# Attention step in a new order: q behind the third transposes, k behind the global values, q, k and V in two banks

### Which function is being tuned?

```python
h = x * rsqrt(mean(x * x, -1) + EPS) * norm_w
q, k, v = proj(w_q), proj(w_k), proj(w_v)                 # (B, 16, 512, 64)
ll = where(tril, einsum('bhnqd,bhnkd->bhnqk', qw, kw) * scale, NEG)     # 128 local keys
_, idx = top_k(scores, 32)
lg = where(idx <= pos, einsum('bhsd,bhgd->bhsg', q, kg) * scale, NEG)   # 32 global keys
attn = softmax(concatenate([ll, lg], -1), -1)
o = a_loc @ vw + attn[..., 128:] @ vg
s = xn + o @ w_out
# the layer, xn = layernorm(x):
x = x + s * silu(ffn(xn))
```

### What does the change do?

TensorE's order in a step. The letters in brackets name the step: before, own, after it.

| before | own first scores, third transposes (before), local values (before), own second scores, global values (before), q and k (after), own first transposes, output, V (after), own second transposes |
|---|---|
| **changed** | own first scores, third transposes (before), q (after), own second scores, local values (before), global values (before), k (after), own first transposes, output, V (after), own second transposes |

q, k and V now alternate between two banks (`xb`); the second and third transposes go to the other two (`ob`), which they share with values and output. ScalarE copies V's second half; VectorE copies both halves of the first transposes. The end of a batch (gating, residual) is no longer spread over the next batch's four steps but done in its first one, in another form with two more VectorE operations. The probabilities of the global keys get a semaphore of their own. Six of a batch's eight gathers are issued in the first step and two in the second (before: three, three, two).

```diff
-            turn_banks = ((sx[0], sy[0]), xb, xb)
+            turn_banks = ((sx[0], sy[0]), ob, ob)
@@ project
-                        if m == 0:
-                            wait_turned(pe, 2, i - 1)
-                        elif m in (2, 3):
-                            wait(pe, o_evac, 2 * i - 5 + m)
...
-                        elif m == 5 and beside_output:
-                            pe.wait_ge(out_read, b * 1)
-                        elif m == 5:
-                            pe.wait_ge(a_evac, i * USES + 4)
-                        o = project_bank(m, beside_output)
+                        if m == 1:
+                            wait(pe, v_evac, i)
+                        else:
+                            wait(pe, a_evac, i * TAKEN + max(m - 1, 0))
+                        o = xb[m % 2]
@@ turn
                     elif k == 1:
-                        pe.wait_ge(a_evac, (i + 1) * USES + 2)
+                        wait(pe, o_evac, 2 * i)
+                        if g == 0:
+                            wait(pe, out_read, b * 1)
@@ tensor: step
                     if before_it:
                         turn(*before_it, 2)
-                        values_local(*before_it)
+                    if after_it:
+                        project(*after_it, (0, 1))
                     scores(b, g, 1)
                     if before_it:
+                        values_local(*before_it)
                         values_global(*before_it)
                     if after_it:
-                        project(*after_it, (0, 1, 2, 3))
+                        project(*after_it, (2, 3))
...
                     if after_it:
-                        project(*after_it, (4, 5), beside)
+                        project(*after_it, (4, 5))
@@ vector: step
                     mask_scores(b, g, 0)
                     mask_scores(b, g, 1)
...
+                    if after_it:
+                        take(*after_it, (0, 1))
                     invert(b, g, 0)
                     mask_scores(b, g, 2)
                     invert(b, g, 1)
                     mask_scores(b, g, 3)
                     if after_it:
-                        take(*after_it, (0, 1, 2))
+                        take(*after_it, (2,))
                     invert(b, g, 2)
                     if after_it:
                         take(*after_it, (3,))
+                    else:
+                        invert(b, g, 3)
+                    for h in range(2):
+                        save_turned(b, g, 0, h)
                     if after_it:
-                        turned_high(b, g, 0)
-                    for part in parts[1]:
-                        finish(b - 1, part)
-                    invert(b, g, 3)
...
+                        invert(b, g, 3)
                     if beside:
-                        finish(b - 1, "s")
+                        experts_sum(b - 1)
+                        gate(b - 1)
+                        gated_sum(b - 1)
+                        gated_output(b - 1)
                     if after_it:
-                        take(*after_it, (4, 5), beside)
+                        take(*after_it, (4,))
+                    if beside:
+                        finish(b - 1)
@@ scalar: step
                     exps(b, g, 0)
-                    exps(b, g, 1)
...
+                    for w in (1, 2):
+                        exps(b, g, w)
                     if before_it:
                         for f in range(2):
                             save_values(*before_it, f)
-                    exps(b, g, 2)
                     exps(b, g, 3)
-                    save_turned(b, g, 0, 0)
                     if g == 0 and not first:
                         tanh_part(b - 1)
+                    if not (last and g == G - 1):
+                        save_v(b if g < G - 1 else b + 1, (g + 1) % G)
@@ gpsimd: step
-                    gather(b, picks[3 * g:3 * g + 3])
+                    first_pick = (0, 6, 8, 8, 8) if b else (0, 3, 6, 8, 8)
+                    gather(b, picks[first_pick[g]:first_pick[g + 1]])
```

More of the change, by code:

```diff
@@ L1173, in stage3 @@
             last_bank = (sx[0], sy[0])
-            USES = 6
+            USES, TAKEN = 6, 5
             RUNS = ((0, 1), (2,), (W - 1, W))
-            turn_banks = ((sx[0], sy[0]), xb, xb)
+            turn_banks = ((sx[0], sy[0]), ob, ob)
             def banks_of(i, k):
@@ L1186, in stage3 @@
             sx_read, sy_read = sem("sx_read"), sem("sy_read")
-            exp_done, rec_ready, prob_ready = (sem(n) for n in ("exp_done", "rec_ready", "prob_ready"))
+            exp_done, rec_ready, prob_ready, probg_ready = (sem(n) for n in
+                ("exp_done", "rec_ready", "prob_ready", "probg_ready"))
+            v_evac = sem("v_evac")
             turn_done = [[sem(f"turn{k}_done{h}") for h in range(2)] for k in range(len(RUNS))]
@@ L1193, in stage3 @@
             vg_saved, e2_ready, wc = sem("vg_saved"), sem("e2_ready"), sem("wc")
-            g_added, silu_ready = sem("g_added"), sem("silu_ready")
+            g_added = sem("g_added")
             prod_ready, lastc = sem("prod_ready"), sem("lastc")
@@ L1211, in turned_from @@
                 return banks_of(i, k)[h][:, 0:len(RUNS[k]) * HG * HP].rearrange("p (m q) -> p m q", q=HP)
[L1213 to L1217, removed]
             block = s3.enter_context(nc.Block())
@@ L1246, in _, with project @@
             def _(pe):
-                def project(b, g, some, beside_output=False):
+                def project(b, g, some):
                     i = b * G + g
@@ L1281, in scores @@
                     if v == 0:
-                        pe.wait_ge(a_evac, i * USES + 4)
+                        pe.wait_ge(a_evac, i * TAKEN + 4)
                         pe.wait_ge(kg_ready, i + 1)
@@ L1309, in values_local @@
                     if some[0] == 0:
-                        pe.wait_ge(a_evac, B * G * USES if i == B * G - 1 else (i + 2) * USES)
-                        if g == 0:
-                            wait(pe, out_read, b * 1)
+                        pe.wait_ge(a_evac, (i + 1) * TAKEN)
+                        pe.wait_ge(v_evac, i + 1)
                         wait(pe, o_evac, i * 2)
+                        if i < B * G - 1:
+                            wait_turned(pe, 2, i + 1)
                     for w in some:
@@ L1335, in turn @@
                     i = b * G + g
-                    if i == B * G - 1:
-                        wait_turned(pe, (k - 1) % len(RUNS), i if k == 0 else i + 1)
+                    if k == 0 and i == B * G - 1:
+                        pe.wait_ge(a_evac, (i + 1) * TAKEN)
+                        pe.wait_ge(v_evac, i + 1)
                     elif k == 0:
                         pe.wait_ge(sy_read, i * W + 3)
+                    elif k == 1 and i == B * G - 1:
+                        wait_turned(pe, 0, i + 1)
                     elif k == 1:
-                        pe.wait_ge(a_evac, (i + 1) * USES + 2)
+                        wait(pe, o_evac, 2 * i)
+                        if g == 0:
+                            wait(pe, out_read, b * 1)
                     else:
@@ L1347, in turn @@
                             pe.wait_ge(prob_ready, i * W + u + 1)
+                        else:
+                            pe.wait_ge(probg_ready, i * W + W)
                         settle(pe)
@@ L1364, in output @@
                         pe.wait_ge(o_evac, b * (2 * G) + 2 * G)
-                        pe.wait_ge(a_evac, ((b + 1) * G + 1) * USES + 3)
                     for w in some:
@@ L1393, in step @@
                     after_it = None if last and g == G - 1 else (b if g < G - 1 else b + 1, (g + 1) % G)
-                    beside = g == 0 and not first
                     scores(b, g, 0)
@@ L1410, in step @@
                         last_output(1, range(G - 1))
-                    if beside:
+                    if g == 0 and not first:
                         output(b - 1, range(W))
                     if after_it:
-                        project(*after_it, (4, 5), beside)
+                        project(*after_it, (4, 5))
                     turn(b, g, 1)
@@ L1435, in _, with save_turned @@
             def _(dve):
-                def turned_high(b, g, k):
-                    dve.wait_ge(turn_done[k][1], b * G + g + 1)
-                    dve.tensor_copy(turned_to(k, 1), turned_from(b * G + g, k, 1)).then_inc(turn_evac[k][1], 1)
+                def save_turned(b, g, k, h):
+                    dve.wait_ge(turn_done[k][h], b * G + g + 1)
+                    dve.tensor_copy(turned_to(k, h), turned_from(b * G + g, k, h)).then_inc(turn_evac[k][h], 1)
                 def mask_scores(b, g, w):
@@ L1456, in invert, with take @@
                     dve.wait_ge(exp_done, n + 1)
-                    wait(dve, prob_ready, n - 1)
+                    wait(dve, probg_ready, n - 1)
                     dve.reciprocal(rec[w % 2][:], ssum[w % 2][:]).then_inc(rec_ready, 1)
```

(74 more changed lines are left out.)

### What did one profiled run look like?

How to read it: one execution, slowest core, us unless ns; L and a number is a source line. 1 busy time by engine, 2 the same in 40 slices (tenths; PEclk the granted TensorE clock), 3 DMA queues, 4 the chain that set the end, 5 groups by cost and what they waited for, 6 DMA issues and landing times.

```text
span 727.2 us, 21377 instructions
## 1 busy us (share of the span) xinstructions
PE 702.6 (97%) x7746; PEld 594.2 (82%) x7746; DVE 496.4 (68%) x2091; ACT 419.1 (58%) x1457; POOL 442.1 (61%) x602
## 2 busy tenths in 40 slices
PE   4999999999999999899999999999999999999996
PEld 3889998898999999677878877877887887878875
DVE  5986677654444453678588588588588588588684
ACT  3233333234434333688598598588589589588582
POOL 4685555644424250388678588587487587597572
PEclk9999999999999999999999999999999999999999
DMA  8940000002153410100001001001001001010011
GB/s 188 281 155 30 23 26 27 30 30 72 55 147 95 145 34 19 35 24 9 13 14 39 13 14 38 13 14 38 14 13 38 13 17 35 13 31 22 12 35 30
DMA packets 44615, 34.41 MB, mean 47 GB/s; under 512 B 4704, under 2 KB 39520, under 8 KB 44512
## 3 DMA queue, kind: packets, MB, share of 16 engines
q1 hardware_dynamic: 39552, 23.48, 11.5%
q0 software_dynamic: 4096, 8.40, 3.8%
q10 hardware_dynamic: 864, 1.18, 0.6%
HBM read 20.98 MB, written 12.06 MB: 45 GB/s over the span
## 4 chain that ended last, share of the span: by engine, by line
PE 55%; DVE 2%; ACT 1%; issue 0%; DVEq 0%
PE bank L1319 8%; PE bank L183 7%; PE bank L1356 7%; PE bank L1369 7%; PE bank L184 6%; PE bank L185 6%; PE bank L1300 5%; PE bank L1329 5%; PE bank L1294 4%; ACT ex L1601 1%; PE bank L1383 1%; DVE late L1486 1%; DVE qT L1467 0%; DVE kT L1469 0%; DVE sm L1449 0%
## 5 line engine op out<-in xcount | busy, mean ns | idle before, releaser
L1601 ACT ACTIVATE ex<-sm,nmx 128x160 f32<-128x160 f32 x512 | 211.7, 425 | 3.9 <-DVE nmx L1449 2.8
L1677 POOL TENSOR_TENSOR prob<-ex,rec 128x512 f32<-128x512 f32 x128 | 132.9, 1038 | 92.5 <-DVE rec L1458 92.4
L1449 DVE CUSTOM_DVE_ANT_0 sm<-bank,maskb 128x160 f32<-128x160 f32 x512 | 133.2, 321 | 30.5 <-PE bank L1300 14.8
L1611 ACT ACTIVATE pT<-bank 128x512 f32<-128x512 f32 (+1 forms) x158 | 73.9, 508 | 98.3 <-PE bank L1356 98.2
L1601 ACT ACTIVATION_READ_ACCUMULATOR ex<-sm,nmx 128x1 f32 x512 | 101.3, 198 | 0.0
L657 ACT ACTIVATE sil<-bank 128x512 f32<-128x512 f32 x64 | 38.3, 598 | 103.2 <-PE bank L185 102.5
L341 POOL DMA_INDIRECT xg_dram<-xn_all,dest_all x64 | 64.8, 1013 | 29.8 <-issue 17.4
L1686 POOL DMA_INDIRECT g_st<-eo_dram,gd x64 | 62.6, 978 | 20.9 <-issue 13.4
L698 PEld LDWEIGHTS bank<-wsd,acts 128*128 128x128 f32 x512 | 67.1, 192 | 6.6 <-DVE acts L521 1.6
L521 DVE TENSOR_TENSOR acts<-sil,bank 128x512 f32<-128x512 f32 x64 | 43.9, 687 | 41.0 <-PE bank L185 33.6
L698 PE MATMUL bank<-wsd,acts 128*128 128x128 f32 x512 | 68.0, 276 | 0.4 <-DVE acts L521 0.4
(11 more groups left out here) (235 smaller groups left out, 1728.6 us busy)
## 6 DMA issues: line engine op xcount, KB each, us to landing
xg_dram<-zeros SPq DMA_DIRECT2D x1, 2560.0 KB, 10.8
xgr<-xg_dram SPq DMA_DIRECT2D x8, 320.0 KB, 3.6
eo_dram<-late SPq DMA_DIRECT2D x8, 320.0 KB, 2.8
wge<-in_L_ffn_rg SPq DMA_DIRECT2D x8, 256.0 KB, 3.7
wue<-in_L_ffn_ru SPq DMA_DIRECT2D x8, 256.0 KB, 4.6
wde<-in_L_ffn_rd SPq DMA_DIRECT2D x8, 256.0 KB, 2.8
xn_all<-in_L_attn_x SPq DMA_DIRECT2D x8, 128.0 KB, 3.8
xg_dram<-xn_all,dest_all POOLq DMA_INDIRECT x64
```

What stands on the lines that cost most here:

```text
L1449: t = dve.tensor_tensor_reduce(out=sm[w % 2][:, c0 + c, :], in0=o[:, c * KEYS:(c + 1) * KEYS], in1=maskb[:, w, :], scale=-1.0, scalar=BIG, ...
L1601: t = act.activation(ex[w % 2][:, c, :], sm[w % 2][:, c, :], ACT.Exp, bias=nmx[w % 2][:, c:c + 1], scale=-1.0, accum_out=ssum[w % 2][:, c: ...
L1611: act.activation(turned_to(k, h), turned_from(b * G + g, k, h), ACT.Copy).then_inc(turn_evac[k][h], 1)
L1677: t = pool.tensor_tensor(dst[:, w, :, :], ex[w % 2][:, :, k0:k1], rec[w % 2][:].unsqueeze(2).to_broadcast([P, HG, k1 - k0]), ALU.mult)
```

### What were the times without the change?

| | |
|---|---|
| time, median of 3 | 728.18 us (728.08 to 728.94) |
| profiled execution: its own time | 728.96 us |
| profiled execution: span | 727.2 us |
| PE busy | 702.6 us (97%) |
| PEld busy | 594.2 us (82%) |
| DVE busy | 496.4 us (68%) |
| ACT busy | 419.1 us (58%) |
| POOL busy | 442.1 us (61%) |

### What was expected?

The prediction took TensorE to bound the attention steps. From 728.2 us it took 2 for the output-bank waits, added 2.5 for the divided projection and 3 for mask waits: 731.7 us; likeliest 731.5, range 726.5 to 737.

### Faster or slower?

Slower: a run takes 1.6% more time than it did.

| | before | after |
|---|---|---|
| time, median | 728.24 us (728.08 to 728.94, 4 runs) | 740.72 us (739.17 to 741.14, 4 runs) |
| ratio | | 1.0163 (95% interval 1.015 to 1.0177) |
| span of the profiled execution | 727.2 us | 737.4 us |
| PE busy | 702.6 us (97%) | 707.1 us (96%) |
| DVE / ACT / POOL busy | 496.4 / 419.1 / 442.1 us | 509.3 / 422.3 / 446.3 us |

The changed kernel is 12.5 us slower. The profiled execution is its fastest one (739.17 us).

A forecast was written before the change was run, and what follows sets the result against it.

The forecast's parts named there:

- TensorE sets the time; no matmul is removed: Attention steps: TensorE busy 349.39 of 350 us, so only joints and waits can give time back; no matmul, transpose or column removed.
- One more change of work, 0.08 us a step, 2.5 us in all: Projection of q and k, split into two runs: entry about 0.11 us, part perhaps returned by neighbouring values; 2.5 us added.
- the neighbours: Local and global values, made adjacent on TensorE: may return part of the 0.11 us entry cost, leaving 0.08 us per step.
- Wait for the masks at the second scores, 0.1 us a step, 3 us: Second scores: TensorE arrives at 534.69 us, VectorE's mask ends at 534.76; with the semaphore a new wait, 3 us over 31.
- Wait for the output bank, -2 us: V's second half after the output product: 0.28 us wait for VectorE's read removed in each of seven batches; nothing replaces it.
- The two extra gating operations: VectorE, per batch: they hide behind 7.4 us of output product.
- The strongest way to the other side: Neighbouring value products save a whole joint, q exactly fills time up to masks: 725.5 us; faster by over 0.2%, chance 0.2.

### Why the prediction had the direction right and the size wrong

The prediction said 731.5 us, 726.5 to 737; measured were 740.7, against 728.2 before. It had the mechanisms of an ordinary step (one of the 20 behind batch 0 that hold no output product and have a step behind them), and missed the size of one of them and the first and last steps.

**Main cause.** The largest part of the 12.5 us is that the projections q and k are no longer one run of four products on a TensorE that was full already, but two runs of two, so that each step enters and leaves them once more. With the mask of the second window cut to half its columns, which takes the wait for the masks away, the changed kernel's ordinary step still took 11.51 us against 11.33 before, 0.18 us more. For the 30 steps behind step 0 and ahead of the last one, an estimate from it is 30 x 0.185 = 5.5 us (the averages are 11.513 and 11.328). That a divided run costs this much without any wait was shown the other way round: the kernel before, with half of the first transposes put between q and k and nothing else changed, went from 727.8 to 738.4 us, 0.35 us a step, of which 0.21 were the projections' and 0.14 the transposes'. The next parts are a wait for VectorE's masks, 3.8 us, and what batch 0 and the last step cost beyond that, 5.0 us; 2.4 us come back behind the output products.

**TensorE sets the time; no matmul is removed.** Right: both traces have 7746 matmuls, and from 350 to 700 us TensorE is listed as busy for 99% in both.

**One more change of work, 0.08 us a step, 2.5 us in all.** This step failed: the mechanism is there, and its size was 0.18 us a step, 5.5 us. The prediction priced the entry alone (0.11 us: first product 0.80, the next 0.69) and took part of it back because local and global values became neighbours. Two things were wrong. The exit costs about as much: of the 1.59 us of a pair, 0.80 and 0.69 are its products and 0.10 is left before the next work starts. And the neighbours gave next to nothing back: local values took 1.92 us on average before and 1.90 after, and global values 1.06 in both.

The entry can be seen in the weight loads. Before, at the border from the global values to q, they start at 537.19, 537.30 and then every 0.23 us:

```profile
537.19 0.19 PEld L183 LDWEIGHTS bank<-hTs,wq 128*128 128x128 f32 x1 [0.76 <-issue]
537.30 0.19 PEld L184 LDWEIGHTS bank<-hTs,wq 128*128 128x128 f32 x1
537.53 0.19 PEld L185 LDWEIGHTS bank<-hTs,wq 128*128 128x128 f32 x1
```

The first load stands beside its own matmul (537.20) and not ahead of it, and the second follows it 0.11 us later; inside the run each load starts with the matmul before it. The Trainium skill, page "TensorE: Matmul & The Clock Gate", section "LDWEIGHTS (loading the stationary operand)", gives a load the number of columns over 1.2 in nanoseconds, an estimate of 107 ns for 128 columns. The 0.11 us between the starts of the first two loads agree with it, while the trace lists each load with a length of 0.19 us. Why the first load is not hidden there was not tested, nor what the 0.10 us of the exit are.

**Wait for the masks at the second scores, 0.1 us a step, 3 us.** Right in kind, and in size partly by luck. It was 0.11 us in an ordinary step and 0.22 in one with an output product, which the prediction had not told apart. With the second mask cut to half its columns the kernel took 736.6 us, 4.1 less. The prediction had TensorE arrive 0.07 us ahead of the masks' end, after a q of 1.49 us, and left 0.03 for the semaphore. Without a wait q takes 1.59 us, as its exit counts too, so that TensorE arrives just when the masks end (3.27 us behind the first scores, in both kernels); and the second scores start 0.11 us behind that end (539.94 and 540.05). The missing exit and the short price of the release cancelled; with the 1.49 us the wait would have been 0.18.

**Wait for the output bank, -2 us.** Right: V's phase behind the output product fell from 1.93 to 1.59 us, 7 x 0.34 = 2.4 us gained, and the second transposes did not wait in its place (0.40 us before and after). The room was 0.80 us and not the 1.4 of the prediction, from V's second half to the second transposes, and it sufficed: VectorE's read of the bank ends 0.55 us ahead of them. The two extra gating operations did hide behind the output product, whose phase is 7.15 us before and 7.17 after (the prediction had 7.4). This is read from the traces alone.

**What the sum left out: the first and last steps.** This is the other step that failed. The prediction counted all 31 projections alike and put at nothing, without a reason, what is different in batch 0 and in the last step; there the traces show 5.0 us.
- The last step, 1.9 us. There is no q to fill the time up to the masks, and ScalarE now takes the third window's exponentials ahead of the value copies that the output product needs. TensorE's old order alone changed nothing (740.6 us); with ScalarE's old order as well the kernel took 738.4 us and the last step 18.72 us, as before. ScalarE's old order alone was not run.
- Step 0, the first one with the projections ahead of it, 1.6 us. With two banks q, k and V wait for each other's copies where nothing else can be done yet; the trace shows q behind V waiting for VectorE, 1.24 us:

```profile
299.71 0.50 PE L183 MATMUL bank<-hTs,wq 128*128 128x512 f32 x1 [1.24 <-DVE vv L1473]
```

- Steps 1 to 3 of batch 0, 2.1 us, of which 3 x 0.18 are the divided run. The rest is in good part third transposes that wait for the last probabilities. One such wait and what stands ahead of it in the trace:

```profile
316.09 0.43 ACT L1598 ACTIVATE ex<-sm,nmx 128x160 f32<-128x160 f32 x1 [1.93 <-POOL probg L1683]
320.49 0.18 DVE L1458 RECIPROCAL rec<-ssum 128x4 f32<-128x4 f32 x1 [0.66 <-ACT ex L1598]
322.04 0.46 PE L1356 MATMUL bank<-ident,prob 64*128 64x64 f32 x8 [0.79 <-POOL prob L1683]
```

  ScalarE waits 1.93 us for GpSimd's probabilities ahead of the third window's exponentials (GpSimd gathers there), a wait in which the old order copied values; so its last exponentials are late, VectorE waits 0.66 us for them before it inverts the last sums, and GpSimd divides late. The next step shows the same with 1.12 and 0.66 us. No run tested it.

**The sum again.** 5.5 (divided run) + 3.8 (masks: 20 x 0.115 + 7 x 0.22) + 1.9 + 1.6 + 1.5 (batch 0 without the divided run) - 2.4 = 11.9 us, against 12.5 measured. The first, second and third of these are shown by runs; the others are readings of the two traces. The prediction had 3.5. Of the 8.4 us between them, 3.0 are the divided run, 0.8 the masks, 5.0 batch 0 and the last step, less 0.4 at the output bank. Either of the two large ones alone would have left the time within the range, at 734.7 or 736.7 us.

**The strongest way to the other side** was that neighbouring value products would save a border whole. Local and global values together took 2.98 us before and 2.96 after: they saved 0.02.

### What carries over to other kernels?

On an engine that is full, count the borders between kinds of work, not only the instructions: price a border as the phase's whole length, from its first matmul to the next phase's, less the products inside, and price it for both neighbours. When an order is changed, go through the first and last step by themselves, as the work that fills a gap in the middle is missing there. And when one wait is taken away, look for the next one behind it: in the last step, when the 1.63 us for the masks went, the wait for a copy behind it grew from 0.54 to 2.22 us.

### What did the runs show of the hardware?

- Dividing 16 transposes into two groups of 8 with projections between them raised their time from 0.64 to 0.78 us, and dividing 4 products into 2 and 2 raised theirs from 2.97 to 3.18 us, with no wait in the trace in either.
- An empty instruction inside a run of products costs TensorE nothing that can be measured: 728.48 against 728.98 us (ratio 0.9995, 0.9985 to 1.0005), with one in each run of q and k.
- Where the second scores waited for VectorE's masks, in all 27 steps behind batch 0 and ahead of the last, they started 0.10 to 0.11 us behind the end of the last mask operation.
- PE "busy" in the trace did not see these losses: 99.4% in the slower kernel against 99.8% from 350 to 700 us, with 75 matmuls fewer.
